# A gated two-layer cross-attention network on one core: keys and values of the second cross attention made in the first one's steps, its units in one stream, power products on two row groups

**Profile.** One profiled execution on the slowest core, in us unless ns is written; L12 is line 12 of the kernel. 1 busy time (PEld: TensorE's weight loads), 2 busy tenths in 40 slices (PEclk: granted clock), 3 DMA queues, 4 the chain that ended last, 5 costly groups with the idle time before them and its releaser, 6 DMA issues.

```text
span 3169.1 us, 35008 instructions
## 1 busy us (share of the span) xinstructions
PE 2627.9 (83%) x10980; PEld 1561.6 (49%) x10980; DVE 1550.8 (49%) x3275; ACT 1004.9 (32%) x2020; POOL 707.4 (22%) x560
## 2 busy tenths in 40 slices
PE   5375767776677999996999999999888999999785
PEld 2353433433333444434776667766555555555443
DVE  7949999999951100112222232322055444444566
ACT  1014343444422112103453344532132233333442
POOL 2423665656652211221000000000032110000003
PEclk9556788888888999996999999999999999999898
DMA  5000110000012000011000000001010100000001
GB/s 158 0 32 31 31 31 30 31 22 23 15 76 101 9 6 6 12 62 54 1 1 0 0 0 0 0 0 62 23 53 33 53 16 16 16 16 0 1 1 47
DMA packets 39692, 84.37 MB, mean 27 GB/s; under 512 B 3896, under 2 KB 14776, under 8 KB 38568
## 3 DMA queue, kind: packets, MB, share of 16 engines
q1 hardware_dynamic: 39592, 83.21, 7.9%
HBM read 79.53 MB, written 3.67 MB: 26 GB/s over the span
## 4 chain that ended last, share of the span: by engine, by line
PE 59%; issue 18%; DVE 17%; ACT 2%; POOL 2%; DMA 1%; DVEq 1%; SPq 0%; ACTq 0%; POOLq 0%
PE psum L1556 7%; PE psum L1677 7%; PE psum L1666 6%; PE psum L1543 6%; PE psum L1829 4%; PE psum L1802 4%; PE psum L1597 3%; DVE arena L1938 3%; PE psum L1747 2%; PE psum L1771 2%; PE psum L1606 2%; PE psum L1724 2%; PE psum L1821 2%; PE psum L1382 2%; PE psum L1811 2%
## 5 line engine op out<-in xcount | busy, mean ns | idle before, releaser
L1556 PE MATMUL psum<-arena 128*112 128x512 f32 x512 | 223.7, 597 | 0.7 <-ACT arena L1137 0.7
L1677 PE MATMUL psum<-arena 128*112 128x512 f32 x512 | 222.3, 592 | 0.6 <-ACT arena L1162 0.6
L1666 PE MATMUL psum<-arena 128*128 128x224 f32 x1024 | 204.4, 359 | 0.0
L1666 PEld LDWEIGHTS psum<-arena 128*128 128x128 f32 x1024 | 193.8, 192 | 8.7 <-issue 6.1
L998 ACT ACTIVATE arena<-psum 112x512 f32<-112x512 f32 (+4 forms) x192 | 100.7, 559 | 304.8 <-PE psum L1481 97.4
L2153 DVE TENSOR_TENSOR arena<-psum,X 112x512 f32<-112x512 f32 x16 | 11.1, 692 | 378.4 <-PE psum L1556 378.4
L1543 PE MATMUL psum<-arena 128*128 128x448 f32 x512 | 193.2, 539 | 0.8 <-ACT arena L1129 0.8
L1300 ACT ACTIVATE arena<-arena 112x750 f32<-112x750 f32 x128 | 116.8, 913 | 205.5 <-DVE arena L2312 205.5
L2312 DVE CUSTOM_DVE_ANT_0 arena<-psum,arena 112x750 f32<-112x750 f32 x128 | 114.8, 934 | 131.8 <-PE psum L1747 131.8
L2077 DVE MATCH_REPLACE8 arena<-arena 112x750 f32<-112x750 f32 x192 | 176.0, 924 | 0.0
L1269 ACT ACTIVATE arena<-psum 128x375 f32<-128x375 f32 (+3 forms) x176 | 87.5, 501 | 266.7 <-PE psum L1802 94.4
(11 more groups left out here) (261 smaller groups left out, 4907.4 us busy)
## 6 DMA issues: line engine op xcount, KB each, us to landing
arena<-in_ctxT SPq DMA_DIRECT2D x16, 1125.0 KB, 5.4
arena<-in_ctx SPq DMA_DIRECT2D x8, 1125.0 KB
arena<-in_L_xattn_W SPq DMA_DIRECT2D x1, 4096.0 KB, 12.2
arena<-in_L_ffn_up_wT SPq DMA_DIRECT2D x1, 4096.0 KB, 12.4
arena<-in_L_ffn_down_wT SPq DMA_DIRECT2D x1, 4096.0 KB, 13.3
X<-in_x SPq DMA_DIRECT2D x4, 896.0 KB, 10.2
arena<-in_L_xattn_W SPq DMA_DIRECT2D x1, 3584.0 KB, 12.6
arena<-in_x SPq DMA_DIRECT2D x16, 224.0 KB, 2.5
```

Source lines behind the costliest of these rows:

```text
L1556: mm = pe.matmul(psum[0:TP, 4 + t % 2, :], gT[:, k, t * TP:(t + 1) * TP], w2[:, k, :], start=k == 0, stop=k == KH - 1)
L1666: mm = pe.matmul(psum[:, bank, j * S:(j + 1) * S], wup[:, k, m * 128:(m + 1) * 128], hTb[:, k, :], start=k == 0, stop=k == KD - 1)
L1677: mm = pe.matmul(psum[0:TP, bank, :], gTb[:, k, t * TP:(t + 1) * TP], wd0[:, k, :], start=k == 0, stop=k == KH - 1)
```

**Timings so far.**

- median of 3 runs: 3174.48 us (3173.11 to 3175.78)
- the profiled execution: 3170.87 us, span 3169.1 us
- busy over the span: PE 2627.9 us (83%), DVE 1550.8 (49%), ACT 1004.9 (32%), POOL 707.4 (22%)
- preparation: ends at about 206 us (first context transfer on the chain of waits at 206.20)
- a step of the first cross attention: 88.8 us (the chain of waits has the same wait at 642.53 and at 731.31)
- the second cross attention: first product on the chain of waits at 2268.95 us, last at 2961.74
- its keys, starts on the chain of waits: 2268.95, 2361.52, 2460.43, 2548.27, 2630.82, 2713.38, 2795.94, 2878.49

**Reference program.**

```python
# B=8 sequences, x (8,224,512), ctx (8,750,384), all float32
x = x + tanh(g_xattn[0]) * L0_xattn(layernorm(x), ctx)   # 4 heads, top 32 of 750 scores, FiLM, long convolution s4d, MLP
x = x + tanh(g_ffn[0])   * L0_ffn(layernorm(x))          # self attention, MoE gate, MLP
x = x + tanh(g_xattn[1]) * L1_xattn(layernorm(x), ctx)   # 8 heads of 64
x = x + tanh(g_ffn[1])   * L1_ffn(layernorm(x))          # int8-like fake quantisation

def L1_xattn(x, context):
    q = x @ W_q; k = context @ W_k; v = context @ W_v     # k and v do not depend on x
    sim = where(mask, q k^T * 64**-0.5, -max)
    return softmax(sim) v @ W_o + b_o

def s4d(x):                                               # within L0_xattn
    powers = exp(dtA[:, :, None] * arange(224))           # complex powers, made by doublings
    K = 2 * einsum('dn,dnl->dl', dC, powers).real         # the power products
    ...
```

**Change tried.** The keys and values of the second cross attention are computed in the steps of the first from the transposed context that it holds, copied out of PSUM by ScalarE, stored to scratch memory in HBM, and loaded back, double-buffered, in the second. The second's steps then hold no key or value products: the 8 units of a sequence follow those of the one before, and the output of the last sequence, and the transposed rows and queries of the next, lie between units 3 and 6. The weights of the quantised MLP are prepared one part per step instead of two, and the steps are written out where a loop was. The doublings run on VectorE alone, and the power products alternate between the two halves of TensorE's rows. Some buffers move: `Zf` and `zt` now lie on `film`, with a wait for `base_ready` ahead of them.

```diff
+
+        Zf = [film[:, q // 2, q % 2, :] for q in range(4)]
+        zt = [film[:, t, 3, :] for t in range(TB)]
         ysb = xin
+        wk1, wv1 = ra(128, KV, D), ra(128, KV, D)
+        kvs = [ra(128, G) for _ in range(2)]
 
 
...
         rc = Region(arena, LATE, late_end)
-        wq1, wk1 = rc(128, KD, D), rc(128, KV, D)
-        wv1, wo1 = rc(128, KV, D), rc(128, KD, D)
+        wq1, wo1 = rc(128, KD, D), rc(128, KD, D)
+        rc.end = ARENA - 64
+        kTc = [None, rc(128, 4, G)]
+        maskc = rc(TP, G)
+        mask_c8 = rc(TP, G, dt=U8)
         rc = Region(arena, attn_at, attn_end)
-        cxTc = rc(128, KV, G)
+        kTc[0] = rc(128, 4, G)
         rc.end = ARENA
+        vc = [rc(GP, GC, D) for _ in range(2)]
+        Pc = [rc(TP, G)]
+        PTc = rc(GP, 2, 2 * GC, S)
+        xc = rc(TP, TB, D)
         Rb = rc(128, S)
-        mask_c8 = rc(TP, G, dt=U8)
-        maskc = rc(TP, G)
-        kTc = rc(128, 4, G)
-        vc = rc(GP, GC, D)
-        Pc = [rc(TP, G) for _ in range(2)]
-        PTc = rc(GP, 2, 2 * GC, S)
...
             return [(n, i) for n, count in groups for i in range(count)]
-        A_BACK1, A_BACK2 = named(("AT", 3), ("cT", 2), ("film", 8)), named(("dft", 4), ("inv", 2))
+        A_BACK1, A_BACK2 = named(("AT", 4), ("cT", 3), ("film", 8)), named(("dft", 4), ("inv", 2))
         A_FRONT = named(("x0T", 2), ("k", 2), ("q", 1))
-        AA = Order((4, 5, 6, 7), [("pre " + n, i) for n, i in A_FRONT] + A_FRONT, A_BACK1 + A_FRONT + A_BACK2,
-                   A_BACK1 + A_BACK2, A_BACK1 + A_BACK2)
+
+        V_FIRST, V_REST = named(("V", 6))[0:4], named(("V", 6))[4:6]
+        K_FIRST, K_REST = named(("K", 8))[0:2], named(("K", 8))[2:8]
+        AA = Order((4, 5, 6, 7),
+                   [("pre " + n, i) for n, i in A_FRONT + K_FIRST + K_REST] + V_FIRST + V_REST + A_FRONT + K_FIRST + K_REST,
+                   V_FIRST + A_BACK1[0:7] + V_REST + A_BACK1[7:] + A_FRONT + K_FIRST + A_BACK2[0:4] + K_REST + A_BACK2[4:],
+                   V_FIRST + A_BACK1[0:7] + V_REST + A_BACK1[7:] + A_BACK2, A_BACK1 + A_BACK2)
+
+        def kv_uses(it, i):
+
...
+            def spill_keys(b, it, kind):
+                for m in range(4):
+                    sp.wait_ge(g_emptied, AA.at(it, (kind + "K", 2 * m + 1)))
                     sp.sem_inc(on["sp"], 1)
-                    sp.wait_ge(maskb_ready, b)
+                    sp.dma_start(keys[b][:, m * G:(m + 1) * G], kvs[m % 2]).then_inc(l_kvs[m % 2], 16)
+
+            def spill_values(it):
+                for i in range(GC):
+                    sp.wait_ge(g_emptied, AA.at(it, ("V", i)))
                     sp.sem_inc(on["sp"], 1)
+                    sp.dma_start(values[it][:, i * D:(i + 1) * D], kvs[i % 2][0:GP, 0:D]).then_inc(l_kvs[i % 2], 16)
+
...
+                sp.wait_ge(l_kvs[i], kv_uses(B - 1, GC) * 16)
+
+            def c_load_keys(b):
+                sp.dma_start(kTc[b % 2], keys[b].rearrange("p (m g) -> p m g", m=4)).then_inc(l_ck[b % 2], 16)
+
+            def c_load_values(b):
+                sp.dma_start(vc[b % 2], values[b].rearrange("p (c d) -> p c d", c=GC)).then_inc(l_cv[b % 2], 16)
+
+            def c_load_mask(b):
+                sp.dma_start(mask_c8, mask1[b].partition_broadcast(TP)).then_inc(c_["l_cmask"], 16)
+            c_load_mask(0)
...
-            with sp.Fori(4, B) as it:
-                c_step(it)
+            for it in range(B - 1):
+                sp.wait_ge(c_["cmask_ready"], it + 1)
+                c_load_mask(it + 1)
+                if it:
+                    sp.wait_ge(c_["cs_full"], it * NPU)
+                c_load_keys(it + 1)
+                if it:
+                    sp.wait_ge(c_["cav_full"], it * HP)
+                c_load_values(it + 1)
+                if it + 1 < len(D_PARTS):
+                    d_raw(it + 1)
             end_phase(sp, 4)
...
             pool.tensor_copy(tmask[:], tmask_u8[:]).then_inc(tmask_ready, 1)
 
-            at = S4_FACTORS
-            for (re, im), doublings in zip(((Ur, Ui), (Vr, Vi)), S4_DOUBLINGS):
-                for to, n, i in doublings:
-                    if i == 0:
-                        at += 2
-                    wr, wi = (s4t[:, 8 + 2 * i + c, :].unsqueeze(1).to_broadcast([128, n, 256]) for c in range(2))
-                    pool.wait_ge(s4, at)
-                    pool.tensor_tensor(im[:, to:to + n, :], im[:, 0:n, :], wr, ALU.mult).then_inc(s4_pool, 1)
...
             def z_imag(b, q):
 
                 pool.wait_ge(g_emptied, AA.at(b + 1, ("dft", 2 * q + 1)))
+                if q == 0:
+                    pool.wait_ge(base_ready, b * 2 + 2)
+                    pool.sem_inc(on["pool"], 1)
                 if not (isinstance(b, int) and b == 0):
                     pool.wait_ge(g_full, AA.at(b, ("inv", 1)))
                 at = 3 * q
                 if q:
                     pool.wait_ge(z_pool, b * 6 + at)
-                pool.tensor_tensor(Zf[:, 2 + q], Xf[:, q], kf[:, 2 + q], ALU.mult).then_inc(z_pool, 1)
-                pool.tensor_tensor(zt[:, 1], Xf[:, 2 + q], kf[:, q], ALU.mult).then_inc(z_pool, 1)
...
                                    MAGIC, None, ALU.subtract).then_inc(d_["w_quant"], 1)
-            for it in range(3):
+            for it in range(B):
                 c_step(it)
-                quantise(2 * it)
-                quantise(2 * it + 1)
-            with pool.Fori(3, B) as it:
-                c_step(it)
+                if it < len(D_PARTS):
...
+            def keep_keys(it, kind, groups):
+                for i in groups:
+                    m, h = divmod(i, 2)
+                    if h == 0:
+                        uses = m // 2 if kind else kv_uses(it, GC + m)
+                        past(act, l_kvs[m % 2], uses * 16)
+                    empty(it, (kind + "K", i), kvs[m % 2][:, h * GH:(h + 1) * GH], 128, GH)
+
+            def keep_values(it, groups):
+                for i in groups:
+                    act.wait_ge(l_kvs[i % 2], kv_uses(it, i) * 16)
+                    empty(it, ("V", i), kvs[i % 2][0:GP, 0:D], GP, D)
...
             pe.wait_ge(s4, S4_POWERS)
             pe.wait_ge(wvf_emptied, 12)
-            for n in range(OCT // 4):
+            for n in range(0, OCT // 4, 2):
                 if n >= 4:
-                    pe.wait_ge(kb_emptied, 2 * (n - 4) + 1)
+                    pe.wait_ge(kb_emptied, 2 * (n - 3) + 1)
                 for i in range(4):
-                    h, o = divmod(4 * n + i, OH)
-                    rows = slice(64 * h, 64 * h + 64)
                     for part, (u, v) in enumerate(((Ur, Vs[0]), (Ui, Vs[1]))):
-                        mm = pe.matmul(psum[:, 4 + n % 4, i * 112:(i + 1) * 112],
-                                       v[rows, 8 * o:8 * o + 8, :].rearrange("p d j -> p (d j)"),
-                                       u[rows, :, 8 * o:8 * o + 8],
-                                       start=part == 0, stop=part == 1)
-                mm.then_inc(kb_full, 1)
+                        for j in range(2):
+                            h, o = divmod(4 * S4_GROUPS[n + j] + i, OH)
+                            rows = slice(64 * h, 64 * h + 64)
+                            mm = pe.matmul(psum[:, 4 + (n + j) % 4, i * 112:(i + 1) * 112],
+                                           v[rows, 8 * o:8 * o + 8, :].rearrange("p d j -> p (d j)"),
+                                           u[rows, :, 8 * o:8 * o + 8],
+                                           start=part == 0, stop=part == 1)
+                            if i == 3 and part == 1:
+                                mm.then_inc(kb_full, 1)
 
             pe.wait_ge(kb_emptied, 2 * (OCT // 4))
             for n in range(4):
...
+            def keys_of(it, kind, groups):
+                for i in groups:
+                    bank = bank_free(it, (kind + "K", i))
+                    m, h = divmod(i, 2)
+                    for k in range(KV):
+                        mm = pe.matmul(psum[:, bank, 0:GH], wk1[:, k, m * 128:(m + 1) * 128],
+                                       cxT[:, k, h * GH:(h + 1) * GH], start=k == 0, stop=k == KV - 1)
+                    mm.then_inc(g_full, 1)
+
+            def values_of(it, groups):
+                for i in groups:
+                    bank = bank_free(it, ("V", i))
+                    for k in range(KV):
+                        mm = pe.matmul(psum[0:GP, bank, :], cxT[:, k, i * GP:(i + 1) * GP], wv1[:, k, :],
+                                       start=k == 0, stop=k == KV - 1)
+                    mm.then_inc(g_full, 1)
 
...
@@ -1499,24 +1587,32 @@
                     pre(0, 0, "pre ")
                     for u in range(2):
                         scores(0, u, AA.at(0, ("pre q", 0)) if u == 0 else None)
+                    pe.wait_ge(l_kvw, 32)
+                    keys_of(0, "pre ", range(8))
                 for j in range(UP):
                     if has_front(it) and j < UP - 1:
                         for u in range(2 * j + 2, 2 * j + 4):
```

(214 more changed lines are left out.)

141 lines of the change are left out of this document (59 added, 82 removed).

**Effect.** The kernel now needs 5.1% less time.

The kernel takes 3013.76 us (3007.23 to 3017.22), against 3175.13 us in the same comparison: ratio 0.9493, 95% interval 0.9481 to 0.9506. That is 161 us less, where 252 were forecast; the time lies above the range.

The account below looks back on a forecast made before the run. The prediction took VectorE to bound the first cross attention and TensorE the second. From 3174 us it took 245 (second attention), added 35 (first) and took 42 (preparation): 2922 us, range 2875 to 2985.

Parts of the forecast that it names:

- The step that failed: First cross attention: 30.8 us of keys and values nearly fill TensorE's idle time, some 24 us a step; 35 us more in all.
- the forecast's 4: First cross attention: 4 us more per step, as TensorE comes close to being the limit.
- store waits: First attention: with TensorE they push steps from 88.8 to about 130 us, kernel about 3220 us; chance of slower 0.02.
- the likeliest case: Whole kernel: faster, predicted 2922 us; chance of faster 0.97.
- The second attention: Second cross attention: TensorE sets the pace; without keys and values a step takes 54 us, the phase saves 245.
- the 51.8 us that the forecast kept: Second cross attention: other work left in a step of 82.56 us once keys (15.14) and values (15.64) are out.
- The start: Second cross attention: about 12 us to the first unit, within a phase of some 465 us.
- The preparation: Preparation: 42 us less in the sum, 25 from VectorE's tensor products and 17 from the power products.
- The power products: Preparation: from 54.2 us they fall to about VectorE's pace in emptying them, 17 us less.
- The doublings: Preparation: VectorE's tensor products, 94.6 us, with TensorE waiting 59.7 for them; 25 us less without GpSimd beside them.

**Why the forecast had the direction right and the size wrong.**

**What made the kernel faster.** Keys and values left the second cross attention, and its units and weight parts were put in a new order; that phase went from 720.6 to 498.3 us, 222 less. It was paid for with 98 us more in the first attention, and the preparation gave 33. Most of that comes from the products that left, but not all. With them cut to stubs of 8 columns in the kernel of before, in seven of the phase's eight steps, it went from 3172.46 to 3050.94 us, a late step from 82.6 to 64.9. With the eighth step, and with the 3.8 us a step that the stubs still took, the products make 140 to 170 of the 222 us; this is an estimate from these runs. The rest belongs to the new order, the second buffers and the weight parts, which no run separated: the changed kernel's late step is 57.4, and its first steps take 55.4 to 57.1 us where they took 92.6, 98.9 and 87.8.

**The step that failed: what keys and values cost in the first attention.** The forecast set 30.8 us of added TensorE work against about 24 us of TensorE idle time a step and took 4 us more a step, 35 in all. It came to 14.0 a step (88.8 to 102.8) and 98 in all. TensorE did not run full: it was busy 91.1 us of a step and idle 11.7. Those 91.1 us are more than the whole step of before, so at this clock (0.94 granted) about 2 of the 14 us would have come in any order, and the forecast's 4 covered them. What the sum left out is the order on the engines. The first value groups stand ahead of the context and FiLM products, and their copies share two staging buffers, so the third copy waits for a store to land. All the FiLM work behind it is late, and VectorE, which sets this phase, stands about 7 us a step for the FiLM bias. With the first four value groups staged in idle memory, and all work kept, the kernel took 2968.79 instead of 3013.76 us, and this phase 817.8 instead of 863.4: the wait for the staging buffers is about 45 us of the 98. Without the values the phase lost 58.4 us, without the keys, which are as much TensorE work, 24.1, without both 81.0.

On VectorE the 14.0 us of a step are these: 6.8 of waiting for the FiLM bias, 2.3 of a longer wait at the turn of the loop (5.3 instead of 3.0 on average), and 4.7 of its own instructions, which took 87.1 us instead of 82.4. Why those took longer was not followed up; without keys and values they still took 84.0.

**The value stores were named, on the losing side only.** The forecast mentioned store waits as the way to a slower kernel, and gave them no term in the likeliest case.

**The second attention: right mechanism, small miss.** Forecast were 245 us and a step of 54; it was 222 and 57.4. The mechanism held: TensorE sets the pace, and the 30.8 us left. But the 51.8 us that the forecast kept held 3.2 us of idle time, for TensorE had been busy 79.4 of 82.6 us, at a granted clock of 1.00; without keys and values that leaves 48.6. In the changed kernel these same products took 52.0 us of a step, at a granted clock of 0.94 to 0.97, and idle time came to 5.4. So of the 5.6 us above 51.8, 3.4 are products that ran longer at the lower clock, for which the forecast had no term, and 2.2 are idle time, for which it had 2. The 32 query products of a late step show it by themselves: 6.05 us before, 6.29 to 7.98 after, and a single one 0.35 us before and up to 0.71 after. The start was as reckoned: the first scores reached VectorE 12.7 us after the phase's first product, and 12 were forecast. The forecast credited the products with all of the gain; the kernel of before with them cut, 121.5 us faster in seven steps where 7 times 30.8 would be 216, shows that they do not bring their full time.

**The preparation: one term right, one too large.** The power products, 17 us forecast, gave 18.9: 62.2 us lay from their start to the Fourier products of the convolution kernel before and 43.3 after, with TensorE's busy time on them down from 54.2 to 24.5 us. The doublings gave 13.8 us instead of 25; the products started at 119.52 instead of 133.31. VectorE alone does the doublings with 48 instructions in 67.2 us (six lines of 11.2); before, its part in them was 32 instructions in 76.3 us (94.6 less 43 small products of 0.425 us). So with GpSimd beside it VectorE took 2.4 us for an instruction that takes 1.4 alone, and GpSimd's help cost VectorE 9 us more than it spared.

**What to carry to other kernels.**

When work is moved into another engine's idle time, idle microseconds are not enough: look at what stands behind the work in the queue of every engine it passes, down to the store that frees a staging buffer, and at how much slack the consumer of that queue has. The same load cost 24 us in one place of the step and 58 in another. And when work leaves a phase, its whole time does not come out: the waits that it covered show, and what remains can run at a lower granted clock. In the old order 30.8 us of products brought 17.7 us (21.5 at most without the stubs that the experiment left in, an estimate), in the new one 25.2.

**What the runs showed of the hardware.**

A store of 250 KB took 5.6 to 5.8 us on the chain of waits in each of the steady steps, and the copy that reuses its buffer waited for its end. The Trainium skill, DMA: Bandwidth & Descriptors, in its section Rules for kernel authors, advises to issue a transfer early and to wait on its semaphore late. The runs agree: with six staging buffers for the values where there were two, the kernel took 45 us less with the same stores.

VectorE's wait at the turn of the loop in the first attention, which no event in the profile ends, was at most 3.1 us before, 6.1 with keys and values, 6.1 with the keys alone, 3.2 with the values alone and 3.0 with neither. Before, and then SyncE's queue after:

```profile
DVE arena L2069 <- issue: 12.1, 5, 3.1
```

```profile
558.90 0.32 SPq L699 DMA_DIRECT2D arena<-in_ctx  x1
```

So the key work brings it, and not by the key stores' own traffic. With keys, SyncE issues the load of the next context only behind the last key store, at 558.90 us, and the load is still under way through the turn at 563.68: from 563 to 570 us 519 of 520 packets were shorter than 2 KB, as the context's rows are and those of the stores are not. In the kernels without keys the load was issued tens of microseconds before the turn (at 593.50 us for a turn at 652.29), and the wait stayed at 3 us. No run moved this load alone, so that it is the cause is not shown.

VectorE's tensor products had almost no fixed part to save: the 48 doublings, 896 elements long on average, took 1.40 us each or 1.56 ns an element of a row, and those of 256 elements 0.425 us or 1.66 ns.
